# Hard attention's last row tile: integer copies and last additions on VectorE, second set of picks packed to four PSUM banks, first set's sums to another bank

### What does this kernel compute?

```python
attn = jnp.einsum('hqd,hkd->hqk', Q, K) * SCALING + energy     # 8 heads of 32
attn = attn + jnp.where(adj > 0, 0.0, -jnp.inf)
attn = jax.nn.softmax(attn, axis=-1)
hard = (attn == jnp.max(attn, axis=-1, keepdims=True)) / HEADS
out = jnp.einsum('hqk,hkd->hqd', hard, V)
x = x + out.transpose(1, 0, 2).reshape(n, EMBED)
```

### What was edited?

For the last tile only: VectorE copies parts 1 to 7 to int32 (ScalarE keeps part 0), parts 5, 6 and 7 are packed to banks 0, 1 and 2 instead of bank 6, the values go to bank 3 instead of 7, and the order on TensorE is the first set's values ahead of parts 4 to 7 and the second set's values behind them. The three closing operations on the tile (`take`) are VectorE's instead of GpSimd's. `PE_PACK` and `PE_VALUES` give the slot (16 to a step) at which a part or a head is issued.

```diff
-                    need(pe, qd_ok, n * 8 - 8 * d + part)
+                    bank = quad_bank(is_last(n, d), part)
+                    if bank < 6:
+                        pe.wait_ge(tt_ok, 16 * T)
+                    else:
+                        need(pe, qd_ok, n * 8 - 8 * d + part)
...
-                            last = pe.matmul(psum[:, 6, P * kb:P * kb + P], picks[:, 4 * quad + h, P * j:P * j + P],
+                            last = pe.matmul(psum[:, bank, P * kb:P * kb + P], picks[:, 4 * quad + h, P * j:P * j + P],
...
                 def values(d, h):
                     need(pe, qd_ok, n * 8 - 8 * d + 4 * (h // 4) + 4)
-                    if h == 0:
+                    bank = 3 if is_last(n, d) else 7
+                    if h == 0 and bank == 3:
+                        pe.wait_ge(tt_ok, 16 * T)
+                    elif h == 0:
                         need(pe, oa_ok, n - d)
...
-                            if PE_PACK[part] == 16 * d + s and has(n, d):
+                            if (LAST_PACK if is_last(n, d) else PE_PACK)[part] == 16 * d + s and has(n, d):
...
-                            if PE_VALUES[h] == 16 * d + s and has(n, d):
+                            if (LAST_VALUES if is_last(n, d) else PE_VALUES)[h] == 16 * d + s and has(n, d):
...
         PE_PACK = (15, 17, 19, 21, 23, 25, 27, 29)
         PE_VALUES = (26, 28, 30, 31, 32, 34, 36, 37)
+        LAST_PACK = (15, 17, 19, 21, 23, 23, 23, 23)
+        LAST_VALUES = (22, 22, 22, 22, 24, 24, 24, 24)
+
+        def is_last(n, d):
+            return isinstance(n, int) and n - d == T - 1
+
+        def quad_bank(last, part):
+            return part - 5 if last and part > 4 else 6
+
+        def take(eng, vec, n, k, par):
+            eng.wait_ge(oa_ok, n + 1)
+            vec.tensor_tensor(o_hl[:, 0], o_hl[:, 0], o_hl[:, 1], ALU.add).then_inc(od_ok, 1)
+            last_byte = o_hl[:, 0].rearrange("p (q b d) -> p q b d", q=2, b=4)[:, :, 3]
+            eng.wait_ge(od_ok, n * 3 + 1)
+            vec.tensor_scalar(last_byte, last_byte, LAST_BYTE_UP, 0.0, ALU.mult, ALU.add).then_inc(od_ok, 1)
+            eng.wait_ge(od_ok, n * 3 + 2)
+            eng.wait_ge(xt_ld[par], k * 16 + 16)
+            vec.tensor_tensor(x_in[par], o_hl[:, 0], x_in[par], ALU.add).then_inc(od_ok, 1)
...
             steps(dve, step)
 
+            for part in range(1, 8):
+                quad, g = part // 4, part % 4
+                if part == 1:
+                    dve.wait_ge(av_ok, 8 * T - 12)
+                if part == 4:
+                    dve.wait_ge(av_ok, 8 * T - 8)
+                dve.wait_ge(pk_ok, 8 * T - 8 + part + 1)
+                dve.tensor_scalar(quads[quad][:, CH * g:CH * g + CH], psum[:, quad_bank(True, part), :], sum(BYTE_BITS),
+                                  None, ALU.add).then_inc(qd_ok, 1)
+            take(dve, dve, T - 1, T // 2 - 1, 1)
...
-                    if has(n, d):
+                    if has(n, d) and not (is_last(n, d) and part):
                         keep_quads(d, part)
...
-                take(n, n // 2, n % 2)
+                if n < T - 1:
+                    take(pool, nc.gpsimd, n, n // 2, n % 2)
```

More of the change, by code:

```diff
@@ L1497, in values @@
                     for j in range(T):
-                        last = pe.matmul(psum[:, 7, 64 * h:64 * h + 64], quad_bytes[h // 4][:, h % 4, P * j:P * j + P],
+                        last = pe.matmul(psum[:, bank, 64 * h:64 * h + 64], quad_bytes[h // 4][:, h % 4, P * j:P * j + P],
                                          G[:, j, :, DH * h:DH * h + DH], start=(j == 0), stop=(j == T - 1))
@@ L1576, in step @@
                         act.activation(o_hl.rearrange("p a (h d) -> p h a d", h=H),
-                                       psum[:, 7, :].rearrange("p (h a d) -> p h a d", h=H, a=2), ACT.Identity,
+                                       psum[:, 3 if is_last(n, 2) else 7, :].rearrange("p (h a d) -> p h a d", h=H, a=2),
+                                       ACT.Identity,
                                        scale=sc[:, 6:7]).then_inc(oa_ok, 1)
                     part, d = (h + 4, 1) if h < 4 else (h - 4, 0)
-                    if has(n, d):
+                    if has(n, d) and not (is_last(n, d) and part):
                         keep_quads(d, part)
@@ L1588, in mask @@
                                         sc[:, 7:8], ALU.mult, ALU.add).then_inc(m3_ok, 1)
[L1590 to L1601, removed]
             pool.wait_ge(l3c, 2)
```

### What did one profiled run look like?

The page is one execution under the profiler, slowest core; times in us unless marked ns, Lnnn a source line. Parts: engine busy times, 40 slices in busy tenths (PEclk is TensorE's granted clock), DMA queues, the critical chain, the costliest instruction groups (busy, mean ns, idle before and its releaser), DMA issues. The chain is left out here.

```text
span 1039.0 us, 22306 instructions
## 1 busy us (share of the span) xinstructions
PE 860.0 (83%) x8326; PEld 590.1 (57%) x8352; DVE 797.6 (77%) x1448; ACT 694.3 (67%) x882; POOL 198.2 (19%) x303
## 2 busy tenths in 40 slices
PE   2547899999968988446988995957999999999996
PEld 2435666666645756322554553623777677677665
DVE  3987678888844566667997676658999999999991
ACT  3976666667641010334776786526999999999995
POOL 1015000000045892500221001110111211121121
PEclk9858899999989999676998998987999999999999
DMA  9910000000000000000000001694000000000000
GB/s 341 414 52 1 1 1 1 1 0 1 1 11 1 2 1 1 1 1 1 1 1 1 2 1 48 167 265 98 12 13 10 15 15 10 10 21 10 11 22 13
DMA packets 24928, 40.97 MB, mean 39 GB/s; under 512 B 2080, under 2 KB 21792, under 8 KB 22816
## 3 DMA queue, kind: packets, MB, share of 16 engines
q1 hardware_dynamic: 20272, 35.92, 10.9%
q10 hardware_dynamic: 4592, 4.20, 1.2%
HBM read 31.72 MB, written 8.39 MB: 39 GB/s over the span
## 5 line engine op out<-in xcount | busy, mean ns | idle before, releaser
L1559 ACT ACTIVATE arena<-arena,row_min 128x2048 fp8e4<-128x2048 f32 x128 | 258.0, 2016 | 15.5 <-DVE row_min L1535 15.5
L1475 PE MATMUL psum<-arena 128*128 128x512 f16 x512 | 156.7, 393 | 28.7 <-DVE row_min L1535 16.6
L1535 DVE CUSTOM_DVE_ANT_0 arena<-psum,arena 128x1024 f32<-128x1024 f32 x128 | 156.4, 1224 | 21.7 <-ACT arena L1559 10.3
L1535 DVE CUSTOM_DVE_ANT_0 arena<-psum,arena,row_min 128x1024 f32<-128x1024 f32 x128 | 162.5, 1280 | 0.6 <-PE psum L1475 0.6
L1488 PEld LDWEIGHTS psum<-byte_bit,arena 128*128 128x128 fp8e4 x2048 | 124.1, 98 | 44.3 <-issue 24.8
L1488 PE MATMUL psum<-byte_bit,arena 128*128 128x128 bf16 x2048 | 137.0, 220 | 7.6 <-ACT arena L1567 7.5
L619 PE MATMUL psum<-arena 128*128 128x512 f16 (+1 forms) x384 | 92.9, 379 | 1.0 <-POOLq L146 1.0
L380 POOL TENSOR_SCALAR arena<-arena,cols 128x256 f32<-128x256 f32 x56 | 30.3, 559 | 309.0 <-DVE cols L358 309.0
L1498 PEld LDWEIGHTS psum<-arena 128*128 128x128 fp8e4 x2048 | 76.2, 97 | 21.2 <-issue 0.7
L1567 ACT ACTIVATE arena<-psum 128x512 int32<-128x512 f32 x128 | 77.6, 607 | 15.2 <-PE psum L1488 14.4
L1498 PE MATMUL psum<-arena 128*128 128x64 f16 x2048 | 81.1, 193 | 0.6 <-issue 0.6
(11 more groups left out here) (228 smaller groups left out, 1677.7 us busy)
## 6 DMA issues: line engine op xcount, KB each, us to landing
arena<-adj SPq DMA_DIRECT2D x16, 1024.0 KB, 8.1
qk_rows<-arena SPq DMA_DIRECT2D x16, 256.0 KB, 4.2
arena<-qk_rows SPq DMA_DIRECT2D x12, 256.0 KB, 5.7
arena<-qk_rows SPq DMA_DIRECT2D x4, 768.0 KB, 13.5
arena<-x ACTq DMA_DIRECT2D x1, 2048.0 KB, 28.9
x_save<-arena SPq DMA_DIRECT2D x1, 2048.0 KB, 6.9
arena<-qk_rows SPq DMA_DIRECT2D x16, 128.0 KB, 5.8
arena<-x_save SPq DMA_DIRECT2D x16, 128.0 KB, 2.0
```

Of the source, the lines that this page charges most:

```text
L1475: last = pe.matmul(psum[:, 2 * buf + c, :], q4[:, h, bass.ds(n * P, P)], k4[:, h, HB * q + CH * c:HB * q + CH * c + CH], start=True, stop= ...
L1535: dve.tensor_tensor_reduce(ms[h % 4][:, q], psum[:, 2 * buf:2 * buf + 2, :].rearrange("p a b -> p (a b)"), m3[par][:, HB * q:HB * q + HB], ...
L1559: act.activation(picks[:, h].rearrange("p (a b) -> p a b", a=2), ms[h % 4], ACT.Sign, bias=row_min[:, 1, h:h + 1], scale=-1.0, saturate=Fa ...
```

### How fast was the old version?

| | |
|---|---|
| time, median of 3 (lowest to highest) | 1037.48 us (1037.31 to 1038.48) |
| profiled execution, its own time | 1040.81 us |
| its span in the profile | 1039.0 us |
| mean granted TensorE clock | 0.925 of full speed |
| busy: TensorE | 860.0 us (83%) |
| busy: VectorE | 797.6 us (77%) |
| busy: ScalarE | 694.3 us (67%) |
| busy: GpSimd | 198.2 us (19%) |

### Did it help?

Change in run time: -0.31%.

The changed kernel took 1035.55 us (median of 16 runs, 1033.85 to 1036.92) against 1037.66 us for the kernel before in the same sessions (median of 16 runs, 1036.53 to 1039.89 but for one of 1512.93). The medians lie 2.1 us apart. The ratio, taken over the fast runs alone and so without that one, is 0.9969 with a 95% interval of 0.9958 to 0.9979, which is 3.2 us, 2.2 to 4.4. The profiled execution took 1035.71 us, its span is 1034.0 us, the mean granted clock 0.922.

A forecast was written before the change was run, and what follows sets the result against it. The prediction took the last tile's drain, where one engine at a time works, as what changes: 2.5 us less up to the values' end plus 1.0 us in the close, 3.5 of 1037.5, gives 1034.0 us, range 1032.4 to 1035.9.

The forecast's parts named there:

- Parts 4 to 7 back to back: Second set's packing in the last tile's drain: 0.89 us each, to 1028.4, copies hidden except the last, to 1029.15.
- Parts 1 to 3 at 1.85 us each: First set's packing in the drain: parts still alternate with their copies, some 1.85 us each; copy 3 ends near 1022.75.
- The values at 2.0 us for a set of four heads: Values matmuls in the drain: 64 of 96 matmuls' pace, 2.0 us a set; the second ends at 1031.2 instead of 1033.75.
- Copies on VectorE at 0.68 us, off the Sign passes: Drain copies: about 0.68 us per 512 columns from PSUM; before, some waited behind a 2.0 us Sign pass on ScalarE.
- The close 1.0 us shorter: Closing operations behind the scaling, moved to VectorE: about 1.05 instead of 2.09 us, so 1.0 us gained.
- The clock as the way to a slower kernel: Drain's 10.5 us of matmuls would double if TensorE's clock fell to 1.2 GHz: near 1044 us; slower had chance 0.03.

### Why was the prediction right, and which cost was too small?

The forecast was a drain (from the end of the last scan to the end of the span) 3.5 us shorter and a time of 1034.0 us, within 1032.4 to 1035.9. The drain became 2.82 us shorter, 1.76 of them ahead of the scaling and 1.02 in the close behind it. The time was 1035.55 us, at a ratio of 0.9969 [0.9958, 0.9979] to the kernel before. It lies only 0.35 us inside the upper end of the range, and single runs of the changed kernel spread over 3.1 us, so that the time fell inside owes something to luck; the mechanism is judged by the steps of the drain.

**Main cause.** TensorE packs the last tile's picks in eight parts of 512 columns, 0 to 3 for the first set of four heads and 4 to 7 for the second. Each part is copied out of PSUM as integers, and when a set's four copies are there, TensorE multiplies them with V (the values); ScalarE's scaling follows. Behind the last scan the packing of the second set's parts waited for the copy of the part before, because all parts shared one PSUM bank. With free banks four parts run in 3.59 us instead of one per 1.83 us. With all parts packed to the one bank again and all else as changed, the scaling began 17.22 us after the last scan instead of 14.06, and the kernel took as long as before (ratio 1.0004 [0.9978, 1.003]). With TensorE's order of before, four banks instead of one brought the scaling from 15.25 to 13.03 us. So ahead of the scaling the change is made up of three steps, taken one after the other: copies on VectorE (with the values in bank 3) 0.57 us less, four banks 2.22 us less, the new order on TensorE 1.03 us more; together 1.76 us less.

The Trainium skill, "PSUM — Partial Sum Buffer", in its summary of rules for kernel authors, advises targeting a different bank when PSUM is read while a matmul runs, and guarding with semaphores by bank. The change follows that rule, and the trace agrees as far as it goes: with another bank for the next part, TensorE packs it while VectorE's copy of 0.69 us still reads the part before, and the parts start 0.90 us apart. What a matmul into a bank that is being read would do, no run here shows.

**Parts 4 to 7 back to back: right.** Forecast 0.89 us each; measured 3.59 us for the four, from 1023.27 to 1026.86 us.

**Parts 1 to 3 at 1.85 us each, and the hand-overs behind them: right in kind, too small in cost.** The part's matmuls (1.07 us), the wait to VectorE (0.02, at part 1 0.10), the copy (0.70) and the wait back to TensorE (0.14) make 1.93 us, and two of the three rounds were 2.00 and 2.19 us; part 2 has a gap of 0.24 us among its weight loads that the kernel before had too. From part 1's start to copy 3's end it took 5.98 us where 5.5 were forecast. Two waits of 0.14 us ahead of the two runs of values stood at nothing in the sum. Counted from part 1's start, the values ended 0.77 us later than forecast: the start of the scaling moved by 1.76 us, not 2.5.

**The values at 2.0 us for a set of four heads: right, by a rounding.** The forecast took 64 of 96 matmuls from a run of 96 in 2.87 us, which makes 1.91 and not 2.0 us; the two runs of 64 took 2.07 and 2.08 us.

**Copies on VectorE at 0.68 us, off the Sign passes: right in size, small in effect.** They took 0.69 us. With ScalarE making the copies again and all else as changed, the scaling began 0.88 us later. ScalarE is the faster copier of 512 columns from PSUM, 0.60 us; what VectorE brings is that it is idle, so copies 1 to 3 do not stand behind Sign passes of 2.0 us. The Trainium skill, "VectorE: DVE Perf Modes", in the section on the TRN2 errata, gives costs from PSUM that make an estimate of 0.66 us for VectorE and 0.57 us for ScalarE at 512 columns; the trace has the same order, 0.69 and 0.60.

**The close 1.0 us shorter: right, for two reasons of which one was seen.** It went from 2.86 to 1.84 us. With GpSimd's close put back it took 2.62 us: 0.78 us is the engine (additions of 0.43 us against 0.72, and shorter gaps). The other 0.24 us GpSimd would have gained by itself: the rewritten helper leaves out two semaphore increments that stood between a wait and an operation, and at these two places GpSimd's gaps fell from 0.19 and 0.22 us to 0.08 and 0.09.

**The clock as the way to a slower kernel: did not happen.** The forecast put the time near 1044 us if the granted clock fell to 1.2 GHz in the denser drain. It was 1.00 of full speed in all three stretches from 1015.80 to 1031.00 us.

**Not in the forecast: the new order costs time.** The forecast had the last copy uncovered in its sum, at 0.75 us, but took the order as given and never compared it with the one before. The new order places all of the first set's values ahead of part 4, so nothing is left to hide the last copy: TensorE stands 0.86 us (1026.86 to 1027.72 us) and the values behind it wait. With the old order and four banks, two heads' values stand between the last part and the values that need its copy, and cover that copy; the scaling began at 13.03 us, 1.03 us earlier than changed, and the kernel took 1033.17 us, a ratio of 0.9955 [0.9939, 0.9971] to the kernel before. With one bank the new order cost 1.97 us. The drains show this; the intervals of the whole times of the two kernels overlap.

### What carries over to other kernels?

Where producer and consumer take turns on one PSUM bank, the pace is the sum of both and of two hand-overs (here 1.05 + 0.7 + 0.16 to 0.24 us); look at what banks are free at that point, above all in a drain, where those of earlier stages are. When banks have untied the two engines, the work that needs no copy belongs behind the last part, to cover its copy, and not ahead of the first. Price a chain of hand-overs by one whole measured round of the new engine pair, or add each wait by name: two waits that were left out made 0.28 of the 0.77 us that the values came late.

The change leaves some of this on the table. Parts 2 and 3 start 1.31 and 3.50 us after the last scan, when the banks of the scores are free and two of them, 4 and 5, are used by nothing; the two parts could be packed there, as parts 5 to 7 are to banks 0 to 2. No run tried it.

### What did the runs show of the hardware?

- A semaphore wait cost 0.02 us where TensorE released VectorE or ScalarE that was already waiting (0.10 us at part 1's copy), and mostly 0.14 us, at times 0.09, where VectorE or ScalarE released TensorE.
- An addition of 128x256 f32 took 0.72 us on GpSimd and 0.43 us on VectorE. Between its dependent operations GpSimd had gaps of 0.08 to 0.10 us, and of 0.19 to 0.22 us with one more semaphore increment between wait and operation; VectorE had 0.03 to 0.04 us.
- Three Sign passes of 2.0 us each run in 5.78 us when nothing stands between them, so each starts about 0.1 us before the one before has ended; a copy of 0.6 us between two of them makes the pace 2.37 us.
